# Shared experts' first units moved ahead of the last router, first expert pairs chosen from four chunks' counts, combination weights of the first pair loaded in three parts

## The chip, the cores and the metric

The kernel runs on one core of a Trainium2 chip. The metric is the device time of one execution in microseconds (us); lower is better. TensorE (PE) multiplies, VectorE (DVE), ScalarE (ACT) and GpSimd (POOL) work elementwise, and SyncE (SP) issues nearly all transfers. Engines run side by side and wait for each other by semaphores, each engine through its instructions in the order in which they are written. A line number L1116 is that of the kernel before.

## The reference

A block of a transformer with adaptive layer norm: 16 batches of 256 tokens, 128 wide. Attention first, then a mixture of 64 routed experts and two shared ones. Cut to what matters:

```python
h = layernorm(x) * (1 + ca) + sa
x = x + ga * causal_attention(h)                    # one head, width 128
h = layernorm(x) * (1 + cb) + sb                    # 4096 tokens
shared = (silu(h @ sg_w.T) * (h @ su_w.T)) @ sd_w.T # inner width 128
scores = sigmoid(h @ gate_w.T) + gate_bias          # 64 experts in 8 groups
keep the 4 groups with the highest maximum, of these the 6 best experts
comb[token, expert] = score / sum of the 6 scores
routed = sum over e of comb[:, e] * ((silu(h @ eg_w[e].T) * (h @ eu_w[e].T)) @ ed_w[e].T)
return x + gb * (shared + routed)
```

## The kernel before

The 4096 tokens are cut into 8 chunks of 512 (NC_ = 8, CT = 512). There are two stages.

**Attention and routing.** A software pipeline over i: in turn i the engines do attention of chunk i - 1, second layer norm and expert rows of chunk i - 2 (`normalised`, `expert_rows` on ACT, `second_rows` on PE, `split_rows` on POOL, which splits the rows in a high and a low half, h2_hi and h2_lo), the router of chunk i - 3 (`router` on PE, `router_tanh` on ACT) and the routing of chunk i - 4 (`route` on DVE in steps 0 to 10, of which 0 to 4 choose groups and stand a turn earlier than 5 to 10, which mask and choose experts). From the chosen scores `combine` on POOL forms the weights comb in two operations and `mark_chosen` a 0/1 mask; the comb of the last chunk is formed on DVE (L1682, L1686). `comb_rows` transposes comb on PE (L1094) and copies it on ACT to combT (L846); SP stores it to comb_dram (`store_comb`), and as rows to a table (`store_comb_rows`). Masking of chunk c (step 5, L1407) waits until comb of chunk c - 1 is formed, as they share a buffer.

**Passes over pairs of experts.** A pass handles two experts for all 8 chunks. The unit for a chunk is: gate and up products on PE (`gate_up`, six matmuls, L1116 to L1118), silu on ACT (L853), weighting by comb on POOL (L709), multiplying with the up product on DVE (hidden, L1481), down product on PE (L1134), adding on DVE (L1493). The pass of the shared experts comes first and has no weights: ACT copies the up product (L859), POOL forms hidden (`shared_hidden`, L659), and ACT copies the down product of chunks 0 to 5 (L862). In the order of PE, the down product of a chunk follows the gate and up products one (shared) or two (passes) chunks on.

**Which experts.** Which pairs get a pass depends on the data. PE sums the 0/1 masks over chunks (`count_chosen`, L1101). The first pairs, passes 0 and 1, are taken before all counts are in: DVE takes those chosen over 512 times (L1661 to L1667), PE gives them their places and names (L1269, L1270, L1277), DVE writes first_pairs (L1684, `pair_known`). In pass 0 the full counts give the rest of the list; experts used by few tokens are handled together apart (rare experts). There are 4 fixed passes, a loop of two passes that runs one or more times as the length of the list asks, and 3 passes after it.

**Loads.** On `pair_known`, SP reads the experts' numbers, loads the weights of pair 0 and of pair 1, then the weights comb of pair 0, a row of comb_dram broadcast over 64 partitions (comb_b, L516), in two halves of 4 chunks. The first half waits for the stores of chunks 0 to 3, the second for all. POOL waits for a half at chunk 0 and chunk 4 of a pass.

What sets the order around the change is written by hand: each engine's program has its own loop, and the steps stand in it where the writer put them.

## Time and profile before

| | us |
|---|---|
| median of 3 runs (lowest to highest) | 338.73 (338.62 to 338.83) |
| the profiled execution | 339.58 |
| its span | 336.8 |
| PE busy | 290.1 (86%) |
| DVE busy | 246.0 (73%) |
| POOL busy | 188.8 (56%) |
| ACT busy | 156.0 (46%) |

The span is cut in 40 slices of 8.4 us each; the digits are the busy tenths of PE and of DVE, then the clock that PE was granted in tenths of full speed, then the busy tenths of POOL:

```profile
PE   8679997788748996988899997689999999996993
DVE  3767789998887821968479569769999992653674
...
POOL 4134565757669354544355586537777764575540
PEclk9999999999975999899799999899999999999999
```

The slices 11 and 12 are the end of attention and routing, slices 12 to 15 hold the shared experts, and pass 0 begins in slice 15. The line of the page for POOL's weighting has 72 instructions, 8 for each of 9 passes. "Idle before" in a row is time in which the engine did nothing ahead of this instruction; the releaser is what ended it.

### The profile page before, as it was taken

To read this page: it belongs to the slowest core of one execution; us is meant where nothing else is said; L and a number is where in the kernel's file an instruction comes from. 1 tells how busy PE (TensorE), PEld (TensorE's weight loads), DVE (VectorE), ACT (ScalarE), POOL (GpSimd) and SP (SyncE) were. 2 spreads that over 40 slices of the span, in tenths; PEclk is the share of its full clock that TensorE was granted. 3 is DMA by queue.
4 is the path that set the end of the run, shared out by engine and by line. 5 is a ranking of instruction groups with operands and counts; after the bars stand their busy time and mean duration, and the time that the engine had idled before them with its cause. 6 is when DMAs were issued, how large, how long until landed. Compare 5 with 4: busy or idle time off the path is not lost.

```text
span 336.8 us, 5428 instructions
## 1 busy us (share of the span) xinstructions
PE 290.1 (86%) x1392; PEld 209.5 (62%) x1392; DVE 246.0 (73%) x782; ACT 156.0 (46%) x348; POOL 188.8 (56%) x204
## 2 busy tenths in 40 slices
PE   8679997788748996988899997689999999996993
PEld 4358885687636664645575665468787855764651
DVE  3767789998887821968479569769999992653674
ACT  2157866777844572212223234336565652321552
POOL 4134565757669354544355586537777764575540
PEclk9999999999975999899799999899999999999999
DMA  5292785776983017950963948705769770290575
GB/s 141 51 287 80 226 204 144 225 187 164 214 219 91 21 47 171 233 127 23 218 112 72 219 108 211 150 16 119 157 133 224 167 150 0 48 210 17 150 202 156
DMA packets 50286, 47.95 MB, mean 142 GB/s; under 512 B 15152, under 2 KB 46032, under 8 KB 47952
## 3 DMA queue, kind: packets, MB, share of 16 engines
q1 hardware_dynamic: 49728, 45.78, 56.9%
q0 software_dynamic: 448, 1.70, 1.8%
q8 instruction: 11, 0.18, 0.3%
q10 hardware_dynamic: 80, 0.13, 0.2%
q14 instruction: 19, 0.16, 0.2%
HBM read 36.32 MB, written 17.58 MB: 160 GB/s over the span
## 4 chain that ended last, share of the span: by engine, by line
PE 44%; DVE 21%; DMA 9%; issue 8%; POOL 7%; ACT 7%; SPq 3%; DVEq 0%; POOLq 0%; ACTq 0%
PE bank L1116 8%; PE bank L1118 7%; PE bank L1117 7%; PE bank L1134 6%; POOL weighted L709 4%; DMA x_all<-x 3%; DMA out<-y_both 2%; PE bank L1128 2%; ACT probs L817 2%; DVE hidden L1481 2%; DVE stats L1329 2%; DMA comb_b<-comb_dram 2%; PE bank L1126 2%; PE bank L1125 2%; DVE rest L1415 2%
## 5 line engine op out<-in xcount | busy, mean ns | idle before, releaser
L709 POOL TENSOR_TENSOR weighted<-silu,comb_b 128x512 f32<-128x512 f32 x72 | 93.1, 1295 | 66.3 <-ACT silu L853 62.3
L853 ACT ACTIVATE silu<-bank 128x512 f32<-128x512 f32 x80 | 47.8, 598 | 93.8 <-PE bank L1118 88.3
L1116 PE MATMUL bank<-h_hi,gu_lo 128*128 128x512 f32 x160 | 81.1, 507 | 3.2 <-DVE hidden L1481 2.6
L1481 DVE TENSOR_TENSOR hidden<-bank,weighted 128x512 f32<-128x512 f32 x72 | 49.2, 684 | 43.4 <-POOL weighted L709 40.1
L1118 PE MATMUL bank<-h_hi,gu_hi 128*128 128x512 f32 x160 | 64.5, 403 | 0.0
L1117 PE MATMUL bank<-h_lo,gu_hi 128*128 128x512 f32 x160 | 64.2, 401 | 0.0
L1493 DVE TENSOR_TENSOR acc<-bank,acc 128x512 f32<-128x512 f32 x74 | 50.1, 678 | 0.1
L1116 PEld LDWEIGHTS bank<-h_hi,gu_lo 128*128 128x128 f32 x160 | 31.2, 195 | 18.4 <-issue 9.6
L1117 PEld LDWEIGHTS bank<-h_lo,gu_hi 128*128 128x128 f32 x160 | 31.2, 195 | 13.6 <-issue 8.9
L1118 PEld LDWEIGHTS bank<-h_hi,gu_hi 128*128 128x128 f32 x160 | 31.0, 194 | 7.1
L1486 DVE TENSOR_TENSOR hid_lo<-hidden,hid_hi 128x512 fp32r<-128x512 f32 x32 | 29.4, 919 | 7.0 <-ACT hid_hi L868 4.4
L1134 PE MATMUL bank<-hidden,wd_full 128*128 128x512 f32 x64 | 33.5, 605 | 0.0
L632 POOL TENSOR_TENSOR rstd<-var_eps,half_neg 128x4 f32<-128x4 f32 x16 | 17.3, 1084 | 28.1 <-DVE var_eps L1344 28.0
L868 ACT CAST hid_hi<-hidden 128x512 fp32r<-128x512 f32 x32 | 19.9, 621 | 23.7 <-DVE hidden L1481 21.5
L1007 PE MATMUL bank<-ident,xn 128*128 128x128 f32 x64 | 9.6, 284 | 8.6 <-ACT xn L790 5.4
L1329 DVE BATCH_NORM_STATS2 stats<-x_all 128x6 f32<-128x128 f32 x64 | 13.8, 276 | 4.3 <-DMA x_all<-x 4.3
L817 ACT ACTIVATE probs<-bank,neg_max 128x128 f32<-128x128 f32 (+1 forms) x32 | 13.1, 421 | 7.4 <-DVE neg_max L1360 7.4
L659 POOL TENSOR_TENSOR hidden<-silu,up_sb 128x512 f32<-128x512 f32 x8 | 10.4, 1303 | 9.9 <-ACT up_sb L859 9.9
L1128 PE MATMUL bank<-hid_lo,wd_hi 128*128 128x512 f32 x32 | 13.3, 414 | 3.1 <-DVE hid_lo L1486 3.1
L780 ACT ACTIVATE hT<-bank,modT 128x256 f32<-128x256 f32 x16 | 8.1, 558 | 14.6 <-PE bank L1007 14.6
L790 ACT ACTIVATE xn<-x_all,shift,rstd 128x128 f32<-128x128 f32 x32 | 13.3, 501 | 3.4 <-POOL shift L635 3.4
L1134 PEld LDWEIGHTS bank<-hidden,wd_full 128*128 128x128 f32 x64 | 12.5, 195 | 2.8
(257 smaller groups left out, 554.5 us busy)
## 6 DMA issues: line engine op xcount, KB each, us to landing
comb_b<-comb_dram SPq DMA_DIRECT2D x36, 512.0 KB, 8.3
tab<-mod_dram SPq DMA_DIRECT2D x16, 384.0 KB, 7.3
x_all<-x SPq DMA_DIRECT2D x8, 256.0 KB, 6.8
tab<-x_all SPq DMA_DIRECT2D x8, 256.0 KB, 2.9
x_dram<-x_all SPq DMA_DIRECT2D x8, 256.0 KB, 3.3
tab<-xn SPq DMA_DIRECT2D x8, 256.0 KB, 3.2
x_all<-x_dram SPq DMA_DIRECT2D x8, 256.0 KB, 5.1
out<-y_both SPq DMA_DIRECT2D x8, 256.0 KB, 2.3
```

What stands on the lines that cost most here:

```text
L709: nc.gpsimd.tensor_tensor(weighted[c % 2][:], silu[c % 2][:], comb_b[u][:, chunk_cols(c)], ALU.mult).then_inc(weighted_done, 1)
L853: nc.scalar.activation(silu[c % 2][:], gate_ps[c % 2][:], ACT.Silu).then_inc(silu_done, 1)
L868: nc.scalar.copy(hid_hi[c % 2][:], hidden[c % 2][:]).then_inc(high_done, 1)
L1116: nc.tensor.matmul(dst[:], gu_lo[u][:, half, :], hi, start=True, stop=False)
L1117: nc.tensor.matmul(dst[:], gu_hi[u][:, half, :], lo, start=False, stop=False)
L1118: nc.tensor.matmul(dst[:], gu_hi[u][:, half, :], hi, start=False, stop=True).then_inc(done, 1)
L1128: nc.tensor.matmul(dst[:], wd_hi[u][:], lo[:], start=False, stop=True).then_inc(down_mm, 1)
L1134: nc.tensor.matmul(out_ps[c % 2][:], wd[:], hidden[c % 2][:], start=True, stop=True).then_inc(down_mm, 1)
L1329: ins = v.bn_stats(stats[k][:, t, :], x_all[:, TPC * c + t, :])
L1481: v.tensor_tensor(hidden[c % 2][:], up_bank(c, ups)[:], weighted[c % 2][:], ALU.mult).then_inc(hidden_done, 1)
L1486: v.tensor_tensor(hid_lo[c % 2][:], hidden[c % 2][:], hid_hi[c % 2][:], ALU.subtract).then_inc(low_done, 1)
L1493: v.tensor_tensor(a, out_ps[c % 2][:], a, ALU.add).then_inc(acc_done, 1)
```

## The change

PE's, ACT's and POOL's pipelines of the first stage now end after turn 8 (`range(NC_ + 1)`), and what turns 9 and 10 held is written out, mixed with the first units of the shared experts: units 0 and 1 stand ahead of and behind the router of chunk 6, unit 2 ahead of the rows of chunk 7. Down products of the shared experts follow their units two chunks on. The up product of a shared unit now waits for ACT's copy (`up_copied`) and no longer for hidden, and POOL's `shared_hidden` waits for the down product two chunks back.

`count_chosen` sums chunks 0 to 3 into bank 4 (FIRST_CHUNKS = 4) and chunks 4 to 7 into bank 6 ahead of pass 0. DVE takes the experts chosen over 512 times in chunks 0 to 3: `common_early` in turn 8, `place_early` and `name_early` in turn 9. The limit of 512 is unchanged.

SP stores comb of chunks 4 and 5 after the weights of pair 0 are loaded, and fetches the first pair's combination weights in three parts, each after the stores it needs: chunks 0 to 3, 4 and 5, 6 and 7; POOL waits for the last at chunk 6 of pass 0 (`comb_in_end`). Output banks are swapped, and the transposes of comb go to bank 5 from chunk 4 on.

```diff
-COMB_BEFORE = {1: NC_ - 2, 4: NC_ - 1}
-FIRST_AT = 1
+COMB_BEFORE = {5: NC_ - 2}
+FIRST_CHUNKS = 4
+KEY_BANK_CHUNKS = 4
...
-        combT_ps, logit_ps, o_ps = [bank[1]] * (NC_ - 2) + [bank[5]] * 2, bank[6], bank[7]
+        combT_ps, logit_ps, o_ps = [bank[1]] * KEY_BANK_CHUNKS + [bank[5]] * (NC_ - KEY_BANK_CHUNKS), bank[6], bank[7]
...
-        out_ps = [bank[4], bank[7]]
+        out_ps = [bank[7], bank[4]]
...
+        first_ps = bank[4][:, 0:TPC * E]
+        place_ps1, count_ps1 = bank[4][0:E, TPC * E:TPC * E + 1], bank[4][0:E, TPC * E + 2:TPC * E + 3]
+        list_ps1 = bank[4][0:1, TPC * E + 4:TPC * E + 4 + FIRST]
...
+            store_comb(4)
+            store_comb_rows(5)
+            store_comb(5)
+
+            sp.wait_ge(comb_out[0], 16 * (1 + NC_ // 4))
+            sp.wait_ge(comb_out[1], 16 * (NC_ // 4))
+            load_comb(who, 1, slice(0, 4 * CT), comb_in[1][0])
+            store_comb_rows(NC_ - 2)
+            store_comb(NC_ - 2)
             who1 = experts_of([first_pairs[0:1, k:k + 1] for k in range(2, 4)])
             sp.wait_ge(pair_split, NC_)
             load_weights(who1, 0)
 
-            sp.wait_ge(comb_out[0], 16 * (1 + NC_ // 4))
-            sp.wait_ge(comb_out[1], 16 * (NC_ // 4))
-            load_comb(who, 1, 0)
+            for n in range(2):
+                sp.wait_ge(comb_out[n], 16 * (NC_ // 2 - n))
+            load_comb(who, 1, slice(4 * CT, 6 * CT), comb_in[1][1])
             store_comb(NC_ - 1)
+            store_comb_rows(NC_ - 1)
             for n in range(2):
                 sp.wait_ge(comb_out[n], 16 * (NC_ // 2 + 1 - n))
-            load_comb(who, 1, 1)
-            store_comb_rows(NC_ - 1)
-            for h in range(2):
-                load_comb(who1, 0, h)
+            load_comb(who, 1, slice(6 * CT, TOKENS), comb_in_end)
+            load_combs(who1, 0)
             sp.wait_ge(tables_done, 1)
...
+                wait(pool, down_mm, c - 1)
...
+            shared_hidden(0)
+            mark_chosen(4)
+            shared_hidden(1)
+            combine(5)
+            split_rows(NC_ - 1)
+            shared_hidden(2)
+            mark_chosen(5)
+            shared_hidden(3)
             combine(NC_ - 2)
             mark_chosen(NC_ - 2)
-            for c in range(NC_):
+            for c in range(4, NC_):
                 shared_hidden(c)
...
+                    if stage == 0 and c == NC_ - 2:
+                        pool.wait_ge(comb_in_end, 32)
...
-            for i in range(NC_ + 3):
-                if 1 <= i <= NC_:
+            for i in range(NC_ + 1):
+                if i >= 1:
                     probabilities(i - 1)
                 if 1 <= i < NC_:
                     key_side(i)
                 if i >= 3:
...
+                if i == NC_:
+                    comb_rows(3)
...
+            shared_values(0)
+            router_tanh(NC_ - 2)
+            shared_values(1)
+            normalised(NC_ - 1)
+            expert_rows(NC_ - 1)
+            shared_values(2)
+            shared_sums(0)
+            router_tanh(NC_ - 1)
+            comb_rows(4)
+            comb_rows(5)
+            for c in range(3, NC_):
                 if c in COMB_BEFORE:
                     comb_rows(COMB_BEFORE[c])
-                shared_step(c)
+                shared_values(c)
+                if c <= FP32_STEPS + 1:
+                    shared_sums(c - 2)
+            comb_rows(NC_ - 1)
...
+            def count_chosen(dst, chunks):
+
+                pe.wait_ge(mask_done, chunks[-1] + 1)
                 for c in chunks:
-                    pe.wait_ge(mask_done, c + 1)
-                    nc.tensor.matmul(count_ps, ones_b[:], chosen[:, tiles(c), :].rearrange("p t e -> p (t e)"),
-                                     start=c in (0, NC_ - 1), stop=c >= NC_ - 2).then_inc(count_mm, 1)
...
+            def shared_down(c):
+                if c == 0:
+                    pe.wait_ge(x2_done, NC_)
+                if c == 1:
+                    pe.wait_ge(pair_known, 1)
+                float32_down(-NC_, wd_shared, c)
+
+            pe.wait_ge(combT_done, KEY_BANK_CHUNKS)
+            gate_up(-NC_, 0, 0, True)
+            count_chosen(first_ps, range(FIRST_CHUNKS))
+            router(NC_ - 2)
+            gate_up(-NC_, 0, 1, True)
+            pe.wait_ge(act_done, 1)
+            nc.tensor.matmul(place_ps1, tri, act[:, 0:1], start=True, stop=True)
+            nc.tensor.matmul(count_ps1, ones_p[0:E, 0:E], act[:, 0:1], start=True,
+                             stop=True).then_inc(pos_mm, 1)
+            gate_up(-NC_, 0, 2, True)
+            second_rows(NC_ - 1)
+            shared_down(0)
+            pe.wait_ge(onehot_done, 1)
+            nc.tensor.matmul(list_ps1, expert_no[0:E, :], onehot[:, 0:FIRST], start=True,
+                             stop=True).then_inc(list_mm, 1)
+            router(NC_ - 1)
+            comb_rows(4)
+            comb_rows(5)
+            for c in range(3, NC_):
                 if c in COMB_BEFORE:
                     comb_rows(COMB_BEFORE[c])
-                    if COMB_BEFORE[c] == NC_ - 1:
-                        pe.wait_ge(pair_known, 1)
-                        count_chosen((NC_ - 1,))
-                    else:
-                        pe.wait_ge(logit_tanh, NC_)
-                        count_chosen(range(NC_ - 1))
-                if c == 0:
-                    pe.wait_ge(combT_done, NC_ - 2)
                 gate_up(-NC_, 0, c, True)
-
-                if c == FIRST_AT:
-                    pe.wait_ge(act_done, 1)
-                    nc.tensor.matmul(place_ps1, tri, act[:, 0:1], start=True, stop=True)
-                    nc.tensor.matmul(count_ps1, ones_p[0:E, 0:E], act[:, 0:1], start=True,
-                                     stop=True).then_inc(pos_mm, 1)
-                if 0 < c <= FP32_STEPS:
-                    float32_down(-NC_, wd_shared, c - 1)
-
-                if c == FIRST_AT + 1:
-                    pe.wait_ge(onehot_done, 1)
-                    nc.tensor.matmul(list_ps1, expert_no[0:E, :], onehot[:, 0:FIRST], start=True,
-                                     stop=True).then_inc(list_mm, 1)
+                if c <= FP32_STEPS + 1:
+                    shared_down(c - 2)
+            comb_rows(NC_ - 1)
+            pe.wait_ge(logit_tanh, NC_)
+            count_chosen(count_ps, range(FIRST_CHUNKS, NC_))
...
+            def common_early():
+
+                dve.wait_ge(count_mm, FIRST_CHUNKS)
+                ranked(v.tensor_reduce(count_f[:], first_ps.rearrange("p (t e) -> p e t", t=TPC), AX_X, ALU.add))
+                after_rank()
+                ranked(v.scalar_tensor_tensor(out=below[:], in0=count_f[0:E, :], scalar=1.0, in1=ident[0:E, 0:E],
+                                              op0=ALU.mult, op1=ALU.mult, accum_out=count_f_e[:]))
+                after_rank()
+                v.tensor_scalar(act[:, 0:1], count_f_e[:], float(SLOTS), None, ALU.is_gt).then_inc(act_done, 1)
+
+            def place_early():
+
+                dve.wait_ge(pos_mm, 1)
+                v.tensor_scalar(base[:], count_ps1, float(FIRST), None, ALU.max)
+                link(v.tensor_copy(pos[:, 0:1], place_ps1))
+                v.tensor_scalar(onehot[:], place_no[0:E, :], pos[:, 0:1], act[:, 0:1], ALU.is_equal,
+                                ALU.mult).then_inc(onehot_done, 1)
+
+            def name_early():
+
+                dve.wait_ge(list_mm, 1)
+                v.tensor_scalar(first_pairs[:], list_ps1, float(E), None, ALU.add).then_inc(pair_known, 1)
```

PE before, from the rows of chunk 7 (the transposes of xn2) on; gate_sb is the router, comb the transposes of comb of chunks 4 and 5, gu the weights of the shared experts:

```order
L1007 MATMUL bank5<-ident,xn2 128x128 [waits xn2_done,h2T_done]
L1007 MATMUL bank5<-ident,xn2 128x128 x3
L1094 MATMUL bank1<-ident,comb0 64x128 [waits combT_done,gT_done,comb_done]
L1094 MATMUL bank1<-ident,comb0 64x128 x3
L1082 MATMUL bank6<-gate_sb,h2T 128x64 [waits logit_tanh,h2T_done]
L1082 MATMUL bank6<-gate_sb,h2T 128x64 x3
L1094 MATMUL bank1<-ident,comb1 64x128 [waits combT_done,gT_done,comb_done]
L1094 MATMUL bank1<-ident,comb1 64x128 x3
L1116 MATMUL bank0<-h2_hi,gu_lo0 128x512 [waits h2_split,pair_split,combT_done]
```

PE now, from the rows of chunk 6 on; chosen with ones_b is the count:

```order
L1045 MATMUL bank5<-ident,xn2 128x128 [waits xn2_done,h2T_done]
L1045 MATMUL bank5<-ident,xn2 128x128 x3
L1156 MATMUL bank0<-h2_hi,gu_lo0 128x512 [waits h2_split,pair_split,combT_done]
L1157 MATMUL bank0<-h2_lo,gu_hi0 128x512
L1158 MATMUL bank0<-h2_hi,gu_hi0 128x512
L1156 MATMUL bank1<-h2_hi,gu_lo0 128x512
L1157 MATMUL bank1<-h2_lo,gu_hi0 128x512
L1158 MATMUL bank1<-h2_hi,gu_hi0 128x512
L1139 MATMUL bank4<-chosen,ones_b 128x256 [waits mask_done]
L1139 MATMUL bank4<-chosen,ones_b 128x256 x3
L1120 MATMUL bank6<-gate_sb,h2T 128x64 [waits logit_tanh,h2T_done]
L1120 MATMUL bank6<-gate_sb,h2T 128x64 x3
```

Behind the rows of chunk 6 there now stand six products of unit 0 and the counts, ahead of router 6; before, the first shared unit stood behind the router of chunk 7 and two transposes of comb.

POOL before, from the comb of chunk 5 on; hidden is that of the shared experts:

```order
L667 TENSOR_TENSOR comb1<-routing,rest 128x256 [waits tab_comb_out1,combT_mm,picked]
L670 TENSOR_TENSOR comb1<-comb1,wsum 128x256 [waits chosen_done]
L640 CAST h2_hi<-h2T 128x512 [waits h2T_done]
L642 TENSOR_TENSOR h2_lo<-h2T,h2_hi 128x512 [waits h2_high]
L676 TENSOR_SCALAR chosen<-comb1 128x256 [waits comb_done]
L667 TENSOR_TENSOR comb0<-routing,rest 128x256 [waits tab_comb_out0,combT_mm,picked]
L670 TENSOR_TENSOR comb0<-comb0,wsum 128x256 [waits chosen_done]
L676 TENSOR_SCALAR chosen<-comb0 128x256 [waits comb_done]
L659 TENSOR_TENSOR hidden0<-silu0,up_sb0 128x512 [waits up_copied]
```

POOL now, from the comb of chunk 4 on:

```order
L680 TENSOR_TENSOR comb0<-routing,rest 128x256 [waits tab_comb_out0,combT_mm,picked]
L683 TENSOR_TENSOR comb0<-comb0,wsum 128x256 [waits chosen_done]
L672 TENSOR_TENSOR hidden0<-silu0,up_sb0 128x512 [waits up_copied]
L689 TENSOR_SCALAR chosen<-comb0 128x256 [waits comb_done]
L672 TENSOR_TENSOR hidden1<-silu1,up_sb1 128x512 [waits up_copied]
L680 TENSOR_TENSOR comb1<-routing,rest 128x256 [waits tab_comb_out1,combT_mm,picked]
L683 TENSOR_TENSOR comb1<-comb1,wsum 128x256 [waits chosen_done]
L652 CAST h2_hi<-h2T 128x512 [waits h2T_done]
L654 TENSOR_TENSOR h2_lo<-h2T,h2_hi 128x512 [waits h2_high]
L672 TENSOR_TENSOR hidden0<-silu0,up_sb0 128x512 [waits down_mm,up_copied]
L689 TENSOR_SCALAR chosen<-comb1 128x256 [waits comb_done]
L672 TENSOR_TENSOR hidden1<-silu1,up_sb1 128x512 [waits down_mm,up_copied]
```

The hiddens of units 0 to 2 (and, behind the last row shown, unit 3) stand among the combs of chunks 4 to 6; before, all eight stood behind the last comb that POOL forms.

SP before, from the last load of pair 1's weights on; comb_b1 is the destination of pair 0's combination weights:

```order
L509 DMA wd_raw0<-w_down 64x128
L516 ISA [waits comb_out1,comb_out0]
L516 DMA comb_b1<-comb_dram 64x2048
L516 ISA
L516 DMA comb_b1<-comb_dram 64x2048
L481 DMA comb_dram<-combT 64x512 [waits combT_done]
L516 ISA [waits comb_out1,comb_out0]
L516 DMA comb_b1<-comb_dram 64x2048
L516 ISA
L516 DMA comb_b1<-comb_dram 64x2048
L477 DMA tab<-comb1 128x4x64 [waits comb_done]
```

SP now, from the last load of pair 0's weights on:

```order
L511 DMA wd_raw1<-w_down 64x128
L485 DMA comb_dram<-combT 64x512 [waits combT_done]
L481 DMA tab<-comb1 128x4x64 [waits comb_done]
L485 DMA comb_dram<-combT 64x512 [waits combT_done]
L517 ISA [waits comb_out1,comb_out0]
L517 DMA comb_b1<-comb_dram 64x2048
L517 ISA
L517 DMA comb_b1<-comb_dram 64x2048
L481 DMA tab<-comb0 128x4x64 [waits comb_done]
L485 DMA comb_dram<-combT 64x512 [waits combT_done]
```

The fetch for chunks 0 to 3 now stands ahead of the weights of pair 1 and behind three stores; before, it stood behind the weights of both pairs.

## Rows read from the trace of the kernel before

**Rows 1.** The chain of waits around pass 0: start us, us, what.

```profile
125.27 0.47 SPq L516
...
125.92 6.20 DMA comb_b<-comb_dram
...
132.19 1.27 POOL weighted L709
```

**Rows 2.** PE's timeline: start us, us, what, in brackets idle before and releaser.

```profile
98.43 1.09 PE L1007 MATMUL bank<-ident,xn 128*128 128x128 f32 x4 [4.74 <-ACT xn L790]
...
104.31 0.79 PE L1116 MATMUL bank<-h_hi,gu_lo 128*128 128x512 f32 x1 [0.67 <-ACT combT L846]
...
126.46 0.39 PE L1116 MATMUL bank<-h_hi,gu_lo 128*128 128x512 f32 x1
...
127.83 1.02 PE L1134 MATMUL bank<-hidden,wd_shared 128*128 128x512 f32 x2
...
134.39 0.79 PE L1116 MATMUL bank<-h_hi,gu_lo 128*128 128x512 f32 x1 [2.58 <-DVE hidden L1481]
...
138.89 1.02 PE L1134 MATMUL bank<-hidden,wd_full 128*128 128x512 f32 x2
...
141.13 1.02 PE L1134 MATMUL bank<-hidden,wd_full 128*128 128x512 f32 x2
```

**Rows 3.** Windows: stretch, length, busy time by engine (instructions), PE's clock, DMA.

```profile
92.00:104.00 12.00, 6.06 (x28) 4.70 (x28) 10.66 (x76) 5.21 (x13) 8.25 (x11) 0.69 0.74 200
...
96.50:110.10 13.60, 10.56 (x38) 7.69 (x39) 10.02 (x71) 7.13 (x13) 10.11 (x13) 0.50 0.46 127
...
134.00:137.40 3.40, 3.01 (x6) 1.83 (x6) 3.37 (x6) 0.60 (x1) 1.95 (x2) 0.51 0.97 231
```

**Rows 4.** DVE's timeline around routing and the first pairs, columns as in rows 2.

```profile
95.05 0.39 DVE L1391 SCALAR_TENSOR_TENSOR routing<-routing,bias_half 128x256 f32<-128x256 f32 x1
...
97.04 0.28 DVE L1404 TENSOR_SCALAR grp_in<-grp_rest 128x32 f32<-128x32 f32 x1
...
99.42 0.09 DVE L1415 MATCH_VALUE_LOAD rest<-top,routing 128x8 f32 x1
...
100.75 0.18 DVE L1421 RECIPROCAL wsum<-wsum 128x4 f32<-128x4 f32 x1
...
110.01 0.42 DVE L1661 TENSOR_REDUCE wqT_sb<-bank 128x64 f32<-128x256 f32 x1 [2.13 <-PE bank L1101]
...
112.11 1.42 DVE L1672 TENSOR_SCALAR onehot<-place_no,pos,act 64x70 f32<-64x70 f32 x1
...
114.98 1.55 DVE L1682 TENSOR_TENSOR comb<-routing,rest 128x256 f32<-128x256 f32 x1
...
116.46 0.14 DVE L1684 TENSOR_SCALAR first_pairs<-bank 1x4 int32<-1x4 f32 x1
```

**Rows 5.** POOL's timeline: a comb and a shared hidden.

```profile
105.85 0.82 POOL L667 TENSOR_TENSOR comb<-routing,rest 128x256 f32<-128x256 f32 x1 [0.34 <-DVE wsum L1421]
...
114.96 1.29 POOL L659 TENSOR_TENSOR hidden<-silu,up_sb 128x512 f32<-128x512 f32 x1 [1.48 <-ACT up_sb L859]
```

**Rows 6.** ACT's timeline: the table load and the first silu.

```profile
104.27 1.28 ACT L853 ACT_TABLE_LOAD   x1
...
105.99 0.60 ACT L853 ACTIVATE silu<-bank 128x512 f32<-128x512 f32 x1 [0.43 <-PE bank L1118]
```

**Rows 7.** The queue of SP: the first load for pair 0.

```profile
118.17 1.47 SPq L505 DMA_DIRECT2D gu_raw<-w_gu  x2
```

**Rows 8.** DMA issues of 126.0 to 127.2: operation, count, KB, us to landing.

```profile
comb_dram<-combT SPq DMA_DIRECT2D x1, 128.0 KB, 5.9
```

**Rows 9.** Tile comb_b: durations of its readers and landing times of its loads.

```profile
L709 POOL TENSOR_TENSOR weighted<-silu,comb_b x72: 1260/1280/1736, 132.2 to 326.3; 128x512 f32<-128x512 f32 x72
...
DMA to landing us min/median/max: 4.5/8.3/13.6
```

**Rows 10.** Line 1407, masking in the routing: durations min, median, max in ns.

```profile
L1407 DVE TENSOR_TENSOR routing<-routing,grp_in x8: 413/416/658, 54.2 to 110.4; 128x256 f32<-128x256 f32 x8
```

133 lines of the change are left out of this document (61 added, 72 removed).

## The prediction

> **What bounds the kernel now.** I read the views in this order: the clock over the span in 40 slices, the chain of waits, each engine's timeline around the shared experts, the queue of SP with its landings, and the windows. Times are microseconds from the span's start.
>
> The slices show two with a low clock a third of the way in, and the windows say where: TensorE has half its clock, 1.2 GHz, from 96.5 to 110.1 [rows 3]. Ahead of that it has nothing to do: it waits 4.74 us for the last chunk's normalised rows, and in 92 to 104 it is busy 6.06 of 12.00 us [rows 2, 3]. The shared experts' first matmul starts only at 104.31, though their rows for six chunks have long been split.
>
> The chain of waits then runs through choosing the first pairs. The pair is known at 116.60 (start 116.46 and 0.14), SP's first load for it goes at 118.17, its combination weights are issued at 125.27 and land at 132.12, and POOL weights chunk 0 of pass 0 at 132.19 [rows 1, 4, 7]. PE has finished the shared experts by then. Pass 0 begins at 126.46, but its third chunk's up product stands still for 2.58 us and starts at 134.39, and the clock falls again, to half, from 134.0 to 137.4 [rows 2, 3].
>
> After that PE sets the pace. The down products of chunks 3 and 4 of pass 0 start at 138.89 and 141.13: 2.24 us a chunk, a gate and up unit of 1.37 (126.46 to 127.83) and a down product of 0.87, the rest [rows 2]. Everything behind counts from these places, as the passes, their loads and the rare experts' tables wait on counts of chunks and on no hour. So I forecast when that down product of chunk 3, now at 138.89, starts; the end moves by the same amount.
>
> **The change part by part.** Units 0 to 2 of the shared experts go into PE's idle time before the last router; the choice of the first pairs goes from seven chunks' counts to four and on DVE to a place more than a chunk of routing earlier; the combination weights of pair 0 are fetched in three parts (chunks 0 to 3, 4 and 5, 6 and 7). PE gets no other work: three units of 1.37, moved.
>
> *PE up to the last router.* The comb transposes of chunk 3 are ready at 91.0 and their copy by ACT takes about as long as a silu, 0.60 [rows 6], so unit 0 starts near 91.6. Its end, the four counts and router 6 take PE to about 94.8, unit 1 to 96.2, unit 2 to 97.9. Router 6 is then no more than 2 us later than now, and its tanh waits anyway for DVE's inverse near 95.1, just ahead of the row at 95.05 [rows 4]. ACT gets a table load of 1.28, a silu of 0.60 and a copy as long before that tanh [rows 6]: from 92.6 this ends at 95.1, so it costs nothing. Tanh now stands behind Silu, where another table could be wanted; the order of the changed kernel has one load there, as before.
> By the Trainium skill ("ScalarE: Activation LUTs", Table sets: the hidden batching unit) functions are loaded in sets and every change of set costs a load. Were Silu and Tanh in different sets, each of the two late tanhs would bring two loads of 1.28 [rows 6], 5.1 us of ACT in all; the built order has none of them, so I put nothing in the sum.
>
> *DVE.* After 95.05 it gets the three ops of the choice (now 110.01 to about 111.0 with one routing op in between): 0.9. A route's first half takes 2.27 (95.05 to 97.32) [rows 4]: 98.2. Now comes what the trace warns of. Ops of DVE with SBUF operands stretch while POOL is at a long tensor_tensor: onehot took 1.42, ending at 113.53, and the last comb 1.55, started 0.02 after POOL's hidden of 114.96, which takes 1.29 [rows 4, 5]. POOL's shared hiddens 0 to 3 now stand among its combs, where DVE is routing. By hand:
> - masking of chunk 5 meets hidden 0 (98.0 to 99.3) and ends near 99.6, not 98.7;
> - onehot comes at 100.5 and meets hidden 1 (100.3 to 101.6): end 101.7;
> - the rest of route 5 (99.42 to 100.93 now, 1.5 [rows 4]) ends at 103.2, the first half of route 6 at 105.4, and the first pairs are known at 105.6, against 116.6. 11.0 us earlier;
> - masking of chunk 6 meets the low half of h2 on POOL, a tensor_tensor of the same size as a hidden, near 105.3 to 106.6: route 6 ends at 109.0; the first half of route 7 meets hidden 3: 112.2; its second half, 2.6, gives 114.9, and comb 7 with a last collision 117.0. That is when it is ready now.
> The onehot row (1.42 against 0.28 for a TENSOR_SCALAR at 97.04 [rows 4]) bounds a collision: 0 to 1.3 each. I charge four full ones and two halves, 5 to 6 us. With none of them comb 7 comes near 112.
> The Trainium skill ("GPSIMD Engine Reference", 1. Specifications) says why: POOL and VectorE share their SBUF interfaces and contend where the DVE op has two SBUF inputs or a two-port mode. The two stretched rows agree. By the page alone every masking and combining op is exposed, so it speaks against this change; my charge goes by the rows.
>
> *SP.* From 105.6 as now: first load 1.57 later (116.60 to 118.17), 2.9 for the four loads, three stores of 1.5, so the weights for chunks 0 to 3 are issued at 111.5 and 112 and land 6.85 later (125.27 to 132.12) [rows 1, 7], at 118.8. Pass 0 wants them near 121.9. The 3.59 us of POOL's wait go, and with them PE's 2.58 us and the second half-clock stretch.
>
> *PE from router 7 to pass 0.* Router 7 and comb 4 by 103.2, comb 5 at 105.2; units 3 and 4 with two downs, 2 x 2.24, end at 109.8. The transposes of comb 6 stand next and wait for POOL's comb 6, which waits for route 6 (109.0) and stands behind hidden 3 (110.1): 110.1 and the comb's two ops (0.82 for the first [rows 5], 0.61 for the second by the timeline) give 111.6. PE waits 1.8 us there; queued behind it are units 5 to 7, for which nobody else waits. Then transposes 0.5, three chunks 3 x 2.24 = 6.7, comb 7's transposes and four counts 1.0: pass 0 could start at 119.9. The split of pair 0's weights on DVE follows comb 7 (117.0), its three ops take 1 us bare and up to 1.3 more with a collision, so up to 119.3 and its own hand-over: I take 120.5.
>
> **Sum.** Pass 0 at 120.5, three chunks' units and two downs to the down product of chunk 2: 120.5 + 2 x 2.24 + 1.37 = 126.3; that of chunk 3 at 128.6. Against 138.89 this is 10.3 us earlier. Where it comes from: pass 0 starts 126.46 - 120.5 = 6.0 earlier; 2.58 of the wait and about 1.7 of the half clock (134.0 to 137.4 had 3.4 us at half [rows 3]) make 4.3.
>
> The profiled execution, 339.58, becomes 329.3 and its span of 336.8 becomes 326.5; 2.8 lie around it. The runs' median was 338.73, 0.85 under the profiled one, so I predict **328.4 us**.
>
> *The last parts of the load.* Chunks 6 and 7 wait on the store of chunk 7's weights: ACT's copy at 120.6, the store lands 5.9 later (as the one issued at 126.44 [rows 8]), two issues 1.1, then 4.5 to 13.6 us to landing [rows 9]. I take 5.4, less than the 6.20 of a load with twice the bytes [rows 1]: 133. Pass 0 wants them at 120.5 + 6 x 2.24 + 2.5 = 136.4. So 3 us of cover. At 13.6 they land at 141.2, 4.8 too late.
>
> **Rivals.**
> 1. *Collisions fewer than charged.* Hidden ops fall between the routing ops. Comb 6 comes at 108 to 109, PE never waits, pass 0 starts near 118.5: 12.3 us off, 326.4. For it: the eight maskings now take 0.41 to 0.66, half of them at most 0.42 [rows 10], though POOL is busy for 8.25 of the 12.00 us to 104 [rows 3]. Against it: POOL has four more long ops in the same stretch.
> 2. *The clock stays low.* PE still has gaps of 0.7 to 1.8 us from 98 to 105, and now a stretch that was busy 6.06 of 12.00 us was followed by 13.6 us at half clock [rows 3]. Had PE half clock from 98 to 110, units 3 and 4 and their downs would take 9.0 and not 4.5 and comb 6 would no longer be what it waits for: 2.7 us back, 331.1. Against it: three units of full work stand in front.
> 3. *The last part comes late*, as above: 4.8 us of POOL's wait, and with it a half-clock stretch of 1.7 as at 134.0: 6.5 given back, 334.9. For it: the slowest of these loads takes 13.6 [rows 9]. Against: 3 us of cover.
> 4. *Slower: two more passes.* The changed kernel takes as first experts those chosen over 512 times in 2048 tokens. Were fewer than four of them, the list would be padded with empty places; beyond 18 places the loop runs twice. That is two passes of 8 x 2.24, 36 us more, 364. It decides from the 19th place on, and the trace has 72 weightings [rows 9], 9 passes, 18 places. Against it: the reference's router on the given inputs names 10 experts over 512 in the first four chunks, the least of them 614 times, and the same four first (0, 2, 6, 24) as after seven chunks; 26 experts are used, 8 of them rare, so 18 remain. That also answers whether the change does what it says.
>
> **Chances.** Forecast 0.52; fewer collisions 0.17; low clock 0.15; late last part 0.09; two more passes 0.01. The rest, 0.06, is several collisions more than charged or a wait I overlook, with a gain of 0 to 4 us or a small loss. A change under 0.2% cannot be told from none here. So faster 0.95, same 0.02, slower 0.03. The range takes in rival 1 and rival 2 with a margin: 326.0 to 332.5.
>
> **What would show it.** First pairs known near 105.6 (before 103: no collisions); comb 6 near 111.6 and PE's wait ahead of its transposes 1 to 2 us; POOL's first weighting behind ACT's silu and not behind a DMA; pass 0's first unit at 119 to 122; no half clock between 110 and the tables of pass 1; onehot and masking over 0.6 us. It is wrong if PE waits over 2 us anywhere in pass 0, if the clock is half past 100, or if there are not 72 weightings.

## The result and the profile after

| | us | ratio to before, 95% interval |
|---|---|---|
| changed kernel, median of 6 runs (325.69 to 330.71) | 327.01 | 0.9633 (0.9597 to 0.9669) |
| kernel before, the same chip, median of 6 (338.46 to 340.88) | 338.78 | |
| forecast | 328.4 (326.0 to 332.5) | |
| profiled execution of the changed kernel, its span | 328.5, 325.6 | |

The kernel is 3.7% faster, 1.4 us more than forecast. Medians here are over all runs; the ratios leave out runs over 1.5% above the fastest of their kernel. The profiled execution went from 339.58 to 328.5: 11.1 us, where the sum said 10.3.

The page's slices of the changed kernel, 8.1 us each, lines as in the table of before:

```profile
PE   8989998688896999896998985989999999997993
DVE  3767789998999758686596689779999982653674
...
POOL 5134565677577855543555796358686754576540
PEclk9999999999998799997999999799999999999999
```

Counted from 0 as before, PE's slice 11, at 4 tenths before, is at 9 or more; the low clock of slices 11 and 12 is now a shorter one in 12 and 13. The windows (columns as in [rows 3]) say where it lies:

```profile
92.00:104.00 12.00, 9.09 (x54) 6.25 (x53) 11.41 (x76) 8.49 (x17) 9.57 (x12) 0.94 0.80 175
102.60:109.46 6.86, 5.96 (x14) 4.04 (x15) 6.45 (x46) 2.56 (x5) 5.41 (x7) 0.50 0.12 27
103.30:110.10 6.80, 6.60 (x17) 4.58 (x18) 6.46 (x40) 2.55 (x5) 5.43 (x6) 0.55 0.17 39
110.10:134.00 23.90, 23.06 (x88) 14.99 (x87) 17.59 (x49) 12.03 (x22) 16.16 (x16) 1.00 0.88 203
```

PE is busy 9.09 of the 12.00 us up to 104, where it was busy 6.06, and from 110.1 to 134 it has its full 2.4 GHz and hardly a gap. Before, PE had half its clock for 13.6 us up to 110.1 [rows 3]; now it has it for 6.8, from 102.6 to 109.5.

PE's timeline: the first shared unit, the transposes of chunk 5, the down product of shared chunk 1, the transposes of chunk 6, pass 0's first unit and the second down product of pass 0, which the forecast took as its mark. The forecast calls it that of chunk 3, behind whose unit it stands; it is the down product of chunk 1, as those of a pass follow their units two chunks on. The instruction is the same before and after, so nothing in the sum depends on the name:

```profile
90.92 0.50 PE L1156 MATMUL bank<-h_hi,gu_lo 128*128 128x512 f32 x1 [0.16 <-ACT combT L867]
...
103.50 1.06 PE L1132 MATMUL bank<-ident,comb 128*64 128x128 f32 x4 [1.34 <-POOL comb L683]
...
106.92 1.91 PE L1174 MATMUL bank<-hidden,wd_shared 128*128 128x512 f32 x2
...
111.71 0.63 PE L1132 MATMUL bank<-ident,comb 128*64 128x128 f32 x4 [0.30 <-POOL comb L683]
...
119.71 0.48 PE L1156 MATMUL bank<-h_hi,gu_lo 128*128 128x512 f32 x1
...
127.93 1.02 PE L1174 MATMUL bank<-hidden,wd_full 128*128 128x512 f32 x2
```

The mark moved from 138.89 [rows 2] to 127.93, 10.96 us; 0.71 of that is no work of the change: DVE reached the place of the routing row of 95.05 [rows 4], where the choice now begins, at 94.34 in this execution, and what it does ahead of that place is as before. From the mark to the end of the span it was 336.8 - 138.89 = 197.9 before and is 325.6 - 127.93 = 197.7 now. So in this profile the whole difference lies ahead of the mark, as the forecast assumed. That stretch scatters by itself: in three further profiles of the changed kernel it took 195.5, 196.7 and 197.8 us.

DVE's timeline, from a group mask of chunk 5 to the combination weights of chunk 7:

```profile
97.11 1.27 DVE L1452 TENSOR_SCALAR grp_in<-grp_rest 128x32 f32<-128x32 f32 x1
...
99.78 0.67 DVE L1662 TENSOR_SCALAR onehot<-place_no,pos,act 64x70 f32<-64x70 f32 x1
...
103.96 0.14 DVE L1668 TENSOR_SCALAR first_pairs<-bank 1x4 int32<-1x4 f32 x1
...
111.76 0.66 DVE L1455 TENSOR_TENSOR routing<-routing,grp_in 128x256 f32<-128x256 f32 x1 [1.45 <-POOL comb L683]
...
115.11 1.40 DVE L1746 TENSOR_TENSOR comb<-comb,wsum 128x256 f32<-128x256 f32 x1
```

The first pairs are known at 104.10 and not at 116.60 [rows 4]. Two of the stretched instructions stand here, 1.27 us for a TENSOR_SCALAR that took 0.28 [rows 4] and 1.40 for the last product; the masking of chunk 7 waited 1.45 us for POOL.

POOL's timeline (hidden values of shared chunk 3, the two instructions that form chunk 6's combination weights, the first weighting of pass 0):

```profile
108.98 1.29 POOL L672 TENSOR_TENSOR hidden<-silu,up_sb 128x512 f32<-128x512 f32 x1 [1.29 <-PE bank L1174]
110.22 0.74 POOL L680 TENSOR_TENSOR comb<-routing,rest 128x256 f32<-128x256 f32 x1
111.05 0.61 POOL L683 TENSOR_TENSOR comb<-comb,wsum 128x256 f32<-128x256 f32 x1
...
121.44 1.27 POOL L730 TENSOR_TENSOR weighted<-silu,comb_b 128x512 f32<-128x512 f32 x1 [0.92 <-ACT silu L874]
```

The first weighting now waits for ACT's silu, where it waited for a DMA until 132.19 [rows 1]. The queue of SP, the three parts of the first pair's combination weights (the last row holds the last part and pair 1's):

```profile
110.62 1.22 SPq L517 DMA_DIRECT2D comb_b<-comb_dram  x2
...
118.16 1.12 SPq L517 DMA_DIRECT2D comb_b<-comb_dram  x2
...
123.02 3.75 SPq L517 DMA_DIRECT2D comb_b<-comb_dram  x6
```

And the tile comb_b, as in [rows 9]: still 72 weightings, so 9 passes.

```profile
L730 POOL TENSOR_TENSOR weighted<-silu,comb_b x72: 1262/1282/1739, 121.4 to 315.0; 128x512 f32<-128x512 f32 x72
...
DMA to landing us min/median/max: 3.5/6.7/11.7
```

### The profile page after: what moved, and what is told of

The parts are those of the page before. It is cut to its first block, busy times and chain, and to the rows that moved or that the text cites. A ratio compares the mean times of both kernels' runs of the same rounds, so it can differ in the third digit from the quotient of the medians.

```text
span 325.6 us, 5444 instructions
## 1 busy us (share of the span) xinstructions
PE 289.3 (89%) x1392; PEld 209.9 (64%) x1392; DVE 247.2 (76%) x782; ACT 155.5 (48%) x348; POOL 188.6 (58%) x204
## 4 chain that ended last, share of the span: by engine, by line
PE 52%; DVE 20%; issue 7%; ACT 7%; POOL 6%; DMA 5%; POOLq 0%; SPq 0%; DVEq 0%; ACTq 0%
PE bank L1156 9%; PE bank L1158 9%; PE bank L1157 9%; PE bank L1174 9%; POOL weighted L730 3%; DMA x_all<-x 3%; PE bank L1168 2%; ACT probs L838 2%; DVE stats L1377 2%; PE bank L1166 2%; PE bank L1165 2%; DVE hidden L1529 2%; ACT hid_hi L891 1%; DVE neg_max L1408 1%; PE bank L1102 1%
## 5 line engine op out<-in xcount | busy, mean ns | idle before, releaser
L1174 PE MATMUL bank<-hidden,wd_full 128*128 128x512 f32 x64 | 32.7, 591 | 0.0
L1165 PE MATMUL bank<-hid_hi,wd_lo 128*128 128x512 f32 x32 | 12.9, 402 | 0.6 <-ACT hid_hi L891 0.6
L1399 DVE TENSOR_SCALAR xn<-x_all,mean_var,rstd 128x128 f32<-128x128 f32 x32 | 11.0, 405 | 2.4 <-POOL rstd L644 2.4
```

Of the source, the lines that this page charges most:

```text
L1174: nc.tensor.matmul(out_ps[c % 2][:], wd[:], hidden[c % 2][:], start=True, stop=True).then_inc(down_mm, 1)
```

## The experiments

There are twelve runs in three groups; those of a group ran on one chip beside the kernel before. Ratios are against it. Single executions scatter by 1 to 2% here, so where less than 1% is at stake the profiles are read from a mark inside the same execution (the instruction that makes first_pairs), which removes what the first stage does in one run and not in another.

### The changed kernel again

No edit. First group.

> The changed kernel again, on the chip of the next three, as their yardstick. Both theories: 326 to 328 us, 0.963 of the kernel before. The granted clock decides which: about 0.98 where the half-clock stretch near 103 to 110 is one shorter, 0.977 where it is as in the first profile.

Measured: 326.17 us median, ratio 0.9606 (0.9550 to 0.9663). PE's timeline ahead of shared unit 5, and a window that the first profile had at half clock:

```profile
110.48 0.63 PE L1132 MATMUL bank<-ident,comb 128*64 128x128 f32 x4 [1.76 <-POOL comb L683]
```

```profile
103.30:110.10 6.80, 5.12 (x20) 3.29 (x20) 6.13 (x40) 4.12 (x7) 6.64 (x8) 1.00 0.16 37
```

Here PE has 2.4 GHz throughout and waits 1.76 us for chunk 6's weights, where it waited 0.30 in the first profile. From the transposes of chunk 5 to those of chunk 6 both do the same 20 instructions. With the full clock all 20 lie in the window, 5.12 us of 6.80; in the first profile 17 of them take 6.60 us of it and the last three end only at 111.4. From first_pairs to pass 0's first unit it takes 14.41 us here (104.06 to 118.47) and 15.75 there (103.96 to 119.71). So the half clock of the first profile cost 1.3 us: part of its slower work lay in what is otherwise PE's wait.

### What each part of the change is worth

Three kernels each take one part back and keep the rest.

*The early pair.* SP asks for pair 0 only when chunk 7's weights exist:

```diff
-            sp.wait_ge(pair_known, 1)
-            who = experts_of([first_pairs[0:1, k:k + 1] for k in range(2)])
-            load_weights(who, 1)
             store_comb(4)
             store_comb_rows(5)
             store_comb(5)
+            sp.wait_ge(pair_known, 1)
+            sp.wait_ge(comb_done, NC_)
+            who = experts_of([first_pairs[0:1, k:k + 1] for k in range(2)])
+            load_weights(who, 1)
```

> The changed kernel, with SP's first load for pair 0 held until comb of the last chunk is formed, near 116.5, as late as the first pairs were known before; the stores of chunks 4 and 5 stand ahead of that wait. The units stay moved. Theory A (moving the units pays nothing unless the pair is known early, as the load then ends last): weights for chunks 0 to 3 land near 128, POOL's first weighting is released by the DMA, PE waits 4 to 5 us in pass 0 and has half clock behind it; about 4 us better than before, 334 to 335 us. Theory B (the units' move alone brings most of it): 329 us or less.

Measured: 335.63 us, ratio 0.9871 (0.9829 to 0.9912), 9.5 us above the changed kernel of this group. DVE's and POOL's timelines:

```profile
121.41 0.29 DVE L1517 CAST gu_hi<-gu_raw 128x256 fp32r<-128x256 f32 x1 [5.75 <-DMA wd_raw<-w_down]
```

```profile
127.24 2.53 POOL L731 TENSOR_TENSOR weighted<-silu,comb_b 128x512 f32<-128x512 f32 x2 [7.95 <-DMA comb_b<-comb_dram]
```

Pass 0 now waits first for the pair's raw weights and then for its combination weights (7.95 us of POOL). The units alone, without an early pair, leave 4.1 us of the 13.6 us gained on this chip (339.75 to 326.17), as theory A had it; the first thing PE waits for is not the combination weights but DVE's split of the raw ones.

*The early units.* Units 0 to 2, their hidden values and the first down product go back behind the last router on PE, ACT and POOL:

```diff
-            gate_up(-NC_, 0, 0, True)
             count_chosen(first_ps, range(FIRST_CHUNKS))
             router(NC_ - 2)
-            gate_up(-NC_, 0, 1, True)
             pe.wait_ge(act_done, 1)
...
             comb_rows(4)
             comb_rows(5)
+            gate_up(-NC_, 0, 0, True)
+            gate_up(-NC_, 0, 1, True)
+            gate_up(-NC_, 0, 2, True)
+            shared_down(0)
```

> The changed kernel, with units 0 to 2 of the shared experts put back behind the last router on PE, ACT and POOL; the early choice and the three-part load stay. Theory A: the shared stage starts near 103 and has the half clock again, pass 0 starts near 125 to 126, but nothing waits for the load: the 4.3 us of the wait and of its half-clock stretch are gained, 333 to 335 us. Theory B: 337 us or more.

Measured: 331.4 us, ratio 0.9761 (0.9702 to 0.9820): 5.2 us above the changed kernel, 8.4 under the one before, and 1.6 us under the lowest time that I had expected of it. Its profile is of the slowest of its five executions, 335.16 us. DVE's timeline in it:

```profile
99.19 0.18 DVE L1448 TENSOR_SCALAR grp_in<-grp_rest 128x32 f32<-128x32 f32 x1
...
100.75 0.31 DVE L1658 TENSOR_SCALAR onehot<-place_no,pos,act 64x70 f32<-64x70 f32 x1
```

With POOL's hidden values gone from between the routing operations, the same TENSOR_SCALAR takes 0.18 us and not 1.27, and onehot 0.31 and not 0.67. PE is what is late: pass 0's first unit starts at 125.46 in this execution. So the forecast was right to charge the move for this, and the move pays all the same.

*The place of the combination weights.* The first part goes behind pair 1's weights, where the kernel before has it:

```diff
-            sp.wait_ge(comb_out[0], 16 * (1 + NC_ // 4))
-            sp.wait_ge(comb_out[1], 16 * (NC_ // 4))
-            load_comb(who, 1, slice(0, 4 * CT), comb_in[1][0])
             store_comb_rows(NC_ - 2)
...
             load_weights(who1, 0)
+            sp.wait_ge(comb_out[0], 16 * (1 + NC_ // 4))
+            sp.wait_ge(comb_out[1], 16 * (NC_ // 4))
+            load_comb(who, 1, slice(0, 4 * CT), comb_in[1][0])
```

> The combination weights of pair 0 for chunks 0 to 3 are asked for behind the weights of pair 1 and chunk 6's store, as the kernel before does, and not ahead of them; all else as changed. Theory A (the load's place is a needed part of the gain): issued near 118.3 instead of 110.6, landing 4 to 8 us later, at 122 to 126, while POOL's first weighting wants them at 120.0: a POOL wait for the DMA of 2 to 6 us and a time 2 to 6 us above the changed kernel's. Theory B (early pairs and early units alone carry the gain, and the transfer is short there because the queue is empty): it lands within 3 us, and the time is within 1 us of the changed kernel's.

Measured: 332.8 us, ratio 0.9826 (0.9793 to 0.9860), 5.5 us above the changed kernel of its group (327.32). POOL's and PE's timelines:

```profile
124.04 2.48 POOL L730 TENSOR_TENSOR weighted<-silu,comb_b 128x512 f32<-128x512 f32 x2 [4.81 <-DMA comb_b<-comb_dram]
```

```profile
126.23 0.51 PE L1156 MATMUL bank<-h_hi,gu_lo 128*128 128x512 f32 x1 [2.36 <-DVE hidden L1529]
```

POOL waits 4.81 us for the load and PE 2.36 us for what follows from it, much like the 2.58 us of [rows 2]. What each part costs when it alone is missing, 9.5, 5.2 and 5.5 us, adds to 20.2, more than the whole gain of 13.6 on the chip of the first two (the third ran on another): each only pays in full where the others are there.

### Three parts or two

```diff
-            for n in range(2):
-                sp.wait_ge(comb_out[n], 16 * (NC_ // 2 - n))
-            load_comb(who, 1, slice(4 * CT, 6 * CT), comb_in[1][1])
...
-            load_comb(who, 1, slice(6 * CT, TOKENS), comb_in_end)
+            load_comb(who, 1, slice(4 * CT, TOKENS), comb_in[1][1])
```

> The combination weights of pair 0 come in two parts again (chunks 0 to 3, chunks 4 to 7), the second issued behind chunk 7's store, so chunk 4's weights are asked for about 5 us later than in the changed kernel. Theory A (the prediction's: a part issued at 123 us lands by 130 and is first wanted at about 130 for chunk 4's weighting): PE waits 0 to 2 us there, 0 to +2 us on the changed kernel, so the split into three parts is worth little by itself. Theory B (the three parts are what keeps pass 0 from stalling in the middle): a wait of over 3 us of POOL for a DMA ahead of chunk 4's weighting, and a time 3 us or more above the changed kernel's.

Measured: 326.23 us, ratio 0.9625 (0.9584 to 0.9666), against 325.8 and 0.9625 for the changed kernel beside it. The waits of POOL from 118 to 140:

```profile
POOL weighted L725 <- ACT silu L869: 8.7, 8, 2.8
```

No wait for a DMA in it. So the third part is not needed for the gain: two halves, as the kernel before has them, do as well once the first is asked for early.

### DVE beside POOL

POOL multiplies a quarter of the columns for chunks 0 to 3:

```diff
-                nc.gpsimd.tensor_tensor(hidden[c % 2][:], silu[c % 2][:], up_sb[c % 2][:],
+                cols = slice(0, CT // 4 if c < 4 else CT)
+                nc.gpsimd.tensor_tensor(hidden[c % 2][:, cols], silu[c % 2][:, cols], up_sb[c % 2][:, cols],
```

> Leaves work out: of the shared experts' hidden values of chunks 0 to 3, POOL multiplies 128 of 512 columns; the rest stay zero. Theory A (the prediction's: POOL's products stretch DVE's instructions beside them, and so push chunk 6's weights back): the TENSOR_SCALAR of grp_in behind chunk 5's groups falls from 1.27 us to about 0.3, onehot from 0.67 to 0.3, wsum's from 0.6 to 0.17; chunk 6's weights are ready 2.5 to 3.5 us sooner against the start of the choice (16.0 us in the changed kernel), and PE's 1.8 us wait ahead of shared unit 5 is gone; pass 0 starts 1.5 to 2 us sooner, then bound by PE's own units: about 1.5 us faster. Theory B (the stretched instructions are long for another reason, such as the operands they read from a bank): they keep their 1.27 and 0.67 us, and only POOL's own 1 us per product is won.

Measured: 325.12 us median of only 4 runs (322.53 to 330.74), ratio 0.959 (0.952 to 0.966), against 327.32 for the changed kernel in the same group; its ratio of 0.9675 (0.9633 to 0.9716) overlaps this one. DVE's and PE's timelines:

```profile
99.19 0.46 DVE L1455 TENSOR_SCALAR grp_in<-grp_rest 128x32 f32<-128x32 f32 x1
...
101.05 0.31 DVE L1665 TENSOR_SCALAR onehot<-place_no,pos,act 64x70 f32<-64x70 f32 x1
```

```profile
109.69 0.63 PE L1135 MATMUL bank<-ident,comb 128*64 128x128 f32 x4
...
117.69 0.48 PE L1159 MATMUL bank<-h_hi,gu_lo 128*128 128x512 f32 x1
```

In the profile theory A held in direction and size; the times agree and do not settle it. The stretched instructions fall to 0.46 and 0.31 us, wsum's to 0.17, and PE no longer waits ahead of the transposes of chunk 6. From first_pairs (104.88) to pass 0's first unit it takes 12.81 us, 1.6 less than 14.41.

It also parts two costs that the forecast had under one name. From the start of the choice to chunk 5's weights on POOL it takes 6.44 us here (96.42 to 102.86) and 7.60 in the first repeat (94.44 to 102.04): 1.2 us are DVE's stretched instructions. From chunk 5's weights to those of chunk 6 it takes 6.77 us (to 109.63) against 8.38 (to 110.42): 1.6 us are POOL's own, as it has both halves of h2, two hidden products and a mask in its queue between the two, and DVE's route 6 had long been ready.

### PE's clock

Ten warm products of bf16 in PE's two gaps, where nothing is waited for:

```diff
             shared_down(0)
+            pe.wait_ge(silu_done, 2)
+            keep_warm(4, bank[2])
             pe.wait_ge(onehot_done, 1)
...
             comb_rows(4)
+            keep_warm(6, bank[2])
             comb_rows(5)
```

> The changed kernel, with ten matmuls of zeros on PE in the gaps of the routing end: four ahead of the wait for onehot, six ahead of the transposes of comb 5. Theory A (the half clock from 103.3 to 110.1 comes from these gaps and made unit 3, unit 4 and the down products late, and through the down product of chunk 1 also hidden 3 and comb 6): no half clock until the tables of pass 1, down product 1 ends near 106.6 and not 108.8, comb 6 is ready near 110.4, and 1 to 2 us are gained, 325 to 326 us. Theory B (DVE's and POOL's chain sets comb 6, and the slow clock lies inside PE's wait for it): PE waits up to 2 us ahead of comb 6 instead, and the time stays within 0.5 us of the changed kernel.

Measured: 326.39 us, ratio 0.962 (0.9565 to 0.9675), against 326.17 and 0.9606 without. The one profile of it has full clock up to pass 0 and the same wait of 1.77 us for chunk 6's weights; but so had the unwarmed kernel beside it, so these runs do not show that the warm products change the clock. They show that there is no gain of 1 us to be had with them while PE waits for POOL anyway.

### A version that goes further

POOL forms chunk 6's weights ahead of shared unit 3's hidden values:

```diff
             mark_chosen(5)
-            shared_hidden(3)
             combine(NC_ - 2)
+            shared_hidden(3)
```

> POOL forms chunk 6's combination weights ahead of the hidden values of shared unit 3; nothing else moves. Theory A (PE's 1.8 us wait ahead of shared unit 5 is set by POOL's order, not by DVE): weights of chunk 6 ready near 109.2 instead of 110.4, PE's wait 0.5 us, DVE's wait of 0.76 us at the masking of chunk 7 shorter or gone, pass 0 starting at 117.2 to 117.5 instead of 118.5, 1 to 1.3 us faster than the changed kernel. Theory B (the start of pass 0 is held by DVE: chunk 7's weights and the split of pair 0's weights, delayed by POOL): the wait moves from chunk 6 to chunk 7 or to the split, and the time stays within 0.5 us.

Measured beside it, the changed kernel once more:

> The changed kernel again, as the yardstick on this chip for the three beside it. Both theories: a ratio to the kernel before of 0.960 to 0.964, and where the clock is full between 103 and 110 us PE waits 1.8 us for chunk 6's combination weights, which POOL forms only behind the hidden values of shared unit 3; where it is half there, the wait is 0.3 us and pass 0 starts 1.2 us later.

The changed kernel: 325.8 us, ratio 0.9625 (0.9573 to 0.9677). The swap: 325.68, ratio 0.9595 (0.9558 to 0.9632). POOL's and PE's timelines of the swap:

```profile
109.22 0.61 POOL L683 TENSOR_TENSOR comb<-comb,wsum 128x256 f32<-128x256 f32 x1
```

```profile
112.06 0.60 PE L1132 MATMUL bank<-ident,comb 128*64 128x128 f32 x4
```

Chunk 6's weights are there at 109.83, 5.1 us behind first_pairs and not 6.4 as beside it, and PE has no wait at its transposes, which it reaches only at 112.06 because this execution, the slowest of the eight, had 6.8 us of half clock ahead of them. From first_pairs to pass 0's first unit it takes 15.32 us (104.70 to 120.02), where the first profile of the changed kernel with as long a half clock took 15.75. The 1 to 1.3 us expected do not show in the time (0.1 us between the medians); with a scatter of 5 us that neither bears out theory A nor rules it out.

In the next one PE and ACT also take both transposes one unit later:

```diff
-COMB_BEFORE = {5: NC_ - 2}
+COMB_BEFORE = {4: NC_ - 3, 6: NC_ - 2}
...
             comb_rows(4)
-            comb_rows(5)
```

> As the one before, and PE and ACT transpose chunk 5's combination weights behind shared unit 3 and chunk 6's behind shared unit 5, so that PE has units to run in both of its waits (1.3 and 1.8 us). Theory A: both waits go, PE is ready for pass 0 at about 115.4, and DVE's split of pair 0 (ends 116.4 to 117.4) becomes the bound: pass 0 starts at 116.5 to 117.5, 1 to 2 us faster than the changed kernel, with a PE wait for gu_lo of 0 to 1.5 us in place of the two. Theory B (the weightings of pass 0 then overtake the first part of the combination weights, which lands 119 to 120): POOL's first weighting waits for a DMA, and the gain is under 0.5 us.

Measured: 324.88 us, ratio 0.9573 (0.9531 to 0.9614). Run again in the third group, with the changed kernel beside it:

> The changed kernel as the yardstick of this call: ratio 0.960 to 0.964. From first pairs known to POOL's first weighting of pass 0 it takes 16.1 us with a full clock and 17.5 us with half a clock behind 103.

> The version with chunk 6's weights formed ahead of shared unit 3's hidden values and the transposes of chunks 5 and 6 one unit later, once more beside the changed kernel, to settle whether it is faster. If the 1.2 us seen between first pairs known and POOL's first weighting (14.9 us instead of 16.1) hold, the ratio is 0.956 to 0.960 and lies 0.3 to 0.4% under the yardstick's; if that was one profile's accident, both ratios are within 0.1% of each other.

Measured in the third group: the changed kernel 327.32, ratio 0.9675 (0.9633 to 0.9716); the further version 325.79, ratio 0.9536 (0.9493 to 0.9579). These two intervals do not overlap, those of the second group do. Over all runs of both groups the median of 14 is 325.6 and of 12 of the changed kernel 326.8, 1.1 us less, with an interval (resampled) from 3.9 faster to 0.9 slower. The profiles are closer. DVE's and PE's timelines of the second run, and two of PE's waits from 96 to 166:

```profile
117.30 0.43 DVE L1519 TENSOR_TENSOR gu_lo<-gu_raw,gu_hi 128x256 fp32r<-128x256 f32 x1
```

```profile
117.89 0.48 PE L1155 MATMUL bank<-h_hi,gu_lo 128*128 128x512 f32 x1
```

```profile
PE bank L1173 <- POOL hidden L672: 1.2, 2, 1.0
...
PE bank L1173 <- DVE first_pairs L1666: 0.6, 1, 0.6
```

From first_pairs to pass 0's first unit both profiles of it take 13.17 us (104.88 to 118.05, 104.72 to 117.89), the two of the changed kernel with full clock 14.41, the third one 14.60. The waits for both transposes are gone, 3.1 us; in their place PE waits 0.6 us for first_pairs (the down product of chunk 1 needs the bank of the list) and 1.0 for the hidden values of shared unit 3, which now stand behind chunk 6's weights. That theory A did not name. DVE's split of pair 0's weights, which it took for the next bound, ends at 117.73, 0.16 before PE gets there, so it is close behind. 1.2 us is what the profiles show; the times agree in direction and do not settle it.

## Why the prediction was right, and where it was not

The mechanism held: units into PE's idle time, an early pair, an early first part. That the size came out as well as it did is in part luck. The first profile's mark moved by 10.96 us, 10.25 without the 0.71, where the forecast had 10.3; but this profile had 6.8 us of half clock, which the forecast had left to a rival. In the two repeats with full clock the mark stands at 126.69 and 126.48, and the choice begins at 94.44 and 94.24, so that the change is worth 11.6 us ahead of the mark in both. By the forecast's own steps:

| step | forecast | first profile | two repeats with full clock |
|---|---|---|---|
| first pairs known | 105.6 | 104.10 | 104.20, 104.01 |
| first part of the weights issued | 111.5 | 110.62 | 110.72, 110.54 |
| chunk 6's weights | 111.6 | 111.66 | 110.42, 110.24 |
| PE's wait for them | 1.8 | 0.30 | 1.76, 1.77 |
| chunk 7's weights | 117.0 | 116.51 | 115.28, 115.09 |
| pass 0's first unit | 120.5 | 119.71 | 118.47, 118.28 |
| the mark, second down product of pass 0 | 128.6 | 127.93 | 126.69, 126.48 |

- *The first pairs* came 1.5 us before their hour: 0.71 by the earlier first stage, the rest because the charge of two full collisions up to there was too much. The products of POOL met grp_in's TENSOR_SCALAR (1.27) and onehot only in its second half (0.67); together with the masking (0.57) they cost 1.5 us where some 2.1 were charged (0.9 and 1.2).
- *The collisions in all* were charged 5 to 6 us up to chunk 7's weights. The stretched instructions cost 4.1, and in addition DVE waited 1.45 us for POOL to form chunk 6's weights, a wait the forecast did not name. The sum of 5.5 is in the range and the parts are not those it spoke of. With full clock they are some 3.5 and 0.76, less than charged, and chunk 7's weights come 1.7 to 1.9 us ahead of the forecast, 0.6 to 0.8 of it by an earlier first stage. So the charge was some 1.1 us too high, rival 1 in part, and the first profile's half clock hid it.
- *Chunk 6's weights and PE's wait.* Of the two reasons given the second held: they stand behind hidden 3. The first, route 6 at 109.0, failed: DVE had it ready at 107.1. Its masking began 0.01 us ahead of the low half of h2 on POOL and kept its 0.43 us, and POOL's instruction took 1.55 and not 1.27. The hour of 111.6 was met in the first profile only because rival 2 had come in part, half clock from 102.6 to 109.5: hidden 3 waited 1.29 us for a down product that took 1.91 us, and PE's own wait shrank to 0.30. In the two repeats with full clock the weights came 1.2 to 1.4 us ahead of the forecast and PE nearly as much ahead of its own hour (108.7 and not 109.8 in the first), so that the wait of 1.8 us came out.
- *Pass 0's start* at 120.5 was the split's hour (up to 119.3 and its hand-over). The split ended at 118.6, before PE was there; PE's own units set the start in every profile of the changed kernel. This step failed: the 0.6 us added for DVE and its hand-over (119.9 to 120.5) were not there.
- *The loads* held. POOL has no wait for a DMA in pass 0; the first part landed 5.8 us behind its issue where 6.85 were taken. The last part was issued at 123.0 and not at 127, since chunk 7's store landed in 2.6 us and not in 5.9 [rows 8], and took 3.7 to land: near 127, where chunk 6's weighting wants it at about 135 (121.44 and six chunks of 2.25). Rival 3 did not happen in any profile, and by the run with two parts there was room to spare.
- *The table.* ACT has two table loads of 1.28 us in the profile, one at the start and one at 91.84 ahead of the first silu, none at the two late tanhs. By the Trainium skill ("ScalarE: Activation LUTs", Table sets: the hidden batching unit) a change of set costs a load; that no load stands between silu at 93.14 and tanh at 94.51 says that both are in one set here.
- *The rest* (passes, loads, tables) moved with the mark to 0.2 us in the first profile, which is less than it scatters (195.5 to 197.8). There were 72 weightings and 9 passes, so rival 4 did not happen.

The text named half a clock past 100 as a sign against it. That sign came in the first profile, and not in two of the three repeats (3.4 us of it in the third). It cost 1.3 us where rival 2 had 2.7, as it lasted 6.8 us and not 12. Two other signs missed as well: with full clock pass 0 began ahead of the 119 to 122 named, and the three maskings took 0.57, 0.43 and 0.66 us, so that only the last was over 0.6. So in the first profile two of the rivals came in part, with opposite signs, and most of their sum cancelled.

## What to carry to other kernels

When one list is made early from fewer counts, look at all that then becomes late: here the gain needed three things at once (something for PE to do, the early pair, the early first part of the load), and each taken back alone cost 5 to 10 us. Count what an in-order engine has in its own queue between two results that others wait for: POOL's five other instructions set chunk 6's weights, not the operands that come from DVE. And where two short waits lie in a row on PE, first try a unit of work in each: here that took 1.2 us off the way to pass 0 in two profiles, though the times do not settle it, while ten warm products brought nothing that the times show.

## What the runs showed of the hardware

- A short DVE instruction that begins while a long tensor_tensor of POOL runs ended within 0.3 us of the end of POOL's: a TENSOR_SCALAR of 0.18 to 0.28 us became 1.27, a product of 0.42 became 1.40. A product of 128x512 that takes 0.68 us alone took 1.04 and ended 0.55 behind POOL's (291.51 in the kernel before). Which ones: TENSOR_SCALAR, TENSOR_TENSOR, CAST and COPY between SBUF operands. Those that read a bank (0.13 and 0.14 us beside hidden 1) were not stretched. In the first repeat MAX8 (0.61 us for four), MATCH_REPLACE8 (0.21) and a small TENSOR_REDUCE (0.18) kept their times beside such products. Where DVE's instruction began first, POOL's was the longer one: 1.55 us and not 1.27 for the low half of h2. By the Trainium skill ("GPSIMD Engine Reference", 1. Specifications) POOL and VectorE contend for their SBUF interfaces where DVE's instruction has two SBUF inputs or a two-port mode; the profiles agree, and what one meeting costs is what is left of POOL's instruction.
- The same kernel had 6.8, 0, 0 and 3.4 us of half clock between 103 and 111 in four profiles. What the granted clock does in one execution is not a property of the kernel alone; 1 us of time in such a stretch can't be read from one profile.
